# Patch embedding with image rows on other partitions, and every group of images in two halves

**Profile.** One profiled execution on the slowest core, in us unless ns is written; L12 is line 12 of the kernel. 1 busy time (PEld: TensorE's weight loads), 2 busy tenths in 40 slices (PEclk: granted clock), 3 DMA queues, 4 the chain that ended last, 5 costly groups with the idle time before them and its releaser, 6 DMA issues.

```text
span 501.6 us, 5449 instructions
## 1 busy us (share of the span) xinstructions
PE 395.4 (79%) x1673; PEld 268.0 (53%) x1673; DVE 363.1 (72%) x731; ACT 285.7 (57%) x501; POOL 137.4 (27%) x181
## 2 busy tenths in 40 slices
PE   2795295999789898968665498991798899888994
PEld 2574142444334446846333398991576577666753
DVE  2882574884959579669778522378999899999986
ACT  1494584985979699768988800031346352544321
POOL 6000000000000016021332000048454476656756
PEclk9799598899899999985777689997599899999998
DMA  7969999979998893380000019530000000000001
GB/s 248 229 172 222 238 224 233 227 208 228 222 221 230 221 235 157 120 128 0 1 1 0 1 23 145 99 71 4 1 0 2 21 2 21 22 22 21 2 22 45
DMA packets 78099, 53.79 MB, mean 107 GB/s; under 512 B 29254, under 2 KB 77078, under 8 KB 77846
## 3 DMA queue, kind: packets, MB, share of 16 engines
q1 hardware_dynamic: 77126, 52.92, 44.4%
q10 hardware_dynamic: 944, 0.53, 0.4%
HBM read 51.11 MB, written 5.47 MB: 113 GB/s over the span
## 4 chain that ended last, share of the span: by engine, by line
DVE 28%; SPq 25%; PE 18%; ACT 12%; issue 10%; DMA 4%; POOL 1%; DVEq 0%; POOLq 0%; ACTq 0%
SPq L261 23%; DVE arena L834 10%; PE ps L1583 6%; PE ps L1492 5%; ACT ring L1180 5%; ACT arena L1225 5%; DVE arena L1387 2%; DMA arena<-toeplitz_copies 2%; PE ps L1000 2%; SPq L284 2%; DMA toeplitz_rows<-arena 2%; PE ps L1002 1%; PE ps L1001 1%; DVE arena L796 1%; DVE arena L715 1%
## 5 line engine op out<-in xcount | busy, mean ns | idle before, releaser
L1492 PE MATMUL ps<-ring,w_patch 128*128 128x512 f32 (+1 forms) x420 | 155.6, 529 | 30.5 <-ACT ring L1180 28.7
L1180 ACT ACTIVATE ring<-arena 32x512 f32<-32x512 f32 (+1 forms) x150 | 146.8, 978 | 38.9 <-issue 34.1
L1492 PEld LDWEIGHTS ps<-ring,w_patch 128*128 128x128 f32 x420 | 81.5, 198 | 104.6 <-issue 80.6
L1332 DVE COPY ring<-arena 84x1536 f32<-84x1536 f32 (+1 forms) x70 | 89.0, 1352 | 51.5 <-DMA arena<-in_x_dram 46.2
L834 DVE COPY_PREDICATED arena<-arena,ps 128x512 f32<-128x512 int32 x99 | 72.1, 733 | 7.8 <-ACT arena L664 0.7
L1000 PE MATMUL ps<-w_hi,ring_hi 128*128 128x512 f32 x132 | 59.7, 452 | 7.3 <-DVE arena L834 7.3
L1112 POOL MEMSET arena<- 64x1024 f32 x8 | 9.7, 1252 | 178.1 <-ACT ring L1180 178.0
L664 ACT ACTIVATE arena<-ps,arena 128x128 f32<-128x128 f32 x132 | 37.5, 367 | 29.2 <-PE ps L1002 29.0
L1002 PE MATMUL ps<-w_hi,ring_lo 128*128 128x512 f32 x132 | 53.5, 405 | 0.0
L1001 PE MATMUL ps<-w_lo,ring_hi 128*128 128x512 f32 x132 | 53.3, 404 | 0.0
L1225 ACT ACTIVATE arena<-ps,stat 64x192 f32<-64x192 f32 x80 | 47.9, 599 | 7.9 <-DVE stat L1374 7.1
(11 more groups left out here) (168 smaller groups left out, 496.9 us busy)
## 6 DMA issues: line engine op xcount, KB each, us to landing
arena<-in_x_dram SPq DMA_DIRECT2D x192, 196.0 KB
arena<-toeplitz_copies SPq DMA_DIRECT2D x48, 128.0 KB, 3.8
toeplitz_copies<-toeplitz_rows SPq DMA_DIRECT2D x1, 3072.0 KB
out_dram<-h SPq DMA_DIRECT2D x14, 128.0 KB, 2.4
arena<-in_L_tok_W_dram SPq DMA_DIRECT2D x1, 1176.0 KB, 6.6
con<-in_constants_dram SPq DMA_DIRECT2D x1, 297.5 KB, 3.0
arena<-in_L_attn_W_proj_dram ACTq DMA_DIRECT2D x1, 256.0 KB, 6.8
arena<-in_L_attn_W_filt_dram ACTq DMA_DIRECT2D x1, 192.0 KB, 7.0
```

The costliest lines, as they stand in the source:

```text
L1180: return act.activation(to, src, ACT.Copy)
L1332: dve.tensor_copy(ring_columns(n, t1 - t0), main_columns(g, t0, t1, p)).then_inc(mains_ready, 1)
L1492: ins = pe.matmul(ps[:, g % 2, t0:t1], w_patch[:, p, q], ring[:, n % RING, q, 0:t1 - t0], start=(p == 0 and q == 0), stop=(p == NPC - 1 an ...
```

**Starting point.**

- median of 3 runs: 504.43 us (503.84 to 505.76)
- profiled execution: its own time: 503.41 us
- its span in the trace: 501.6 us
- busy in the span: PE, DVE, ACT, POOL: 79%, 72%, 57%, 27%
- image loads: DMAs, KB each: 192, 196.0
- mean granted TensorE clock: 0.897
- first image DMA issued, last one issued: 1.7 us, 184.4 us

**Reference program.**

```python
patches = X.reshape(B, C, 8, 28, 8, 28)                    # B = 64, C = 3
patches = patches.transpose(0, 2, 4, 1, 3, 5).reshape(B, 64, C * 28 * 28)
tokens = jnp.einsum('bpi,hi->bph', patches, W) + b         # HID = 128
h = concatenate([class_token, tokens], 1) * pos_embed
h = h + long_convolution(layernorm(h))                     # 3 stages of FFT products
h = h + mixture_of_experts(layernorm(h))                   # 16 experts, top 1, limited capacity
```

**Change tried.**

- Image rows: channel 2 goes to partitions 0 to 27 with one DMA for each image, as before in size. Channels 0 and 1 each take two DMAs for each image, one for the even and one for the odd rows of a patch, 14 rows each, onto partitions 32+2c+u, and from there in steps of 4 up to 87. Partitions 28 to 31 hold zeros, which a small DMA from the constants writes once for each slot. The copies and the weights cover 88 partitions where they covered 84, and the weights are sorted to match, with 4 instructions on VectorE where there was 1.
- Units: every group is worked through as two halves of 256 tokens. The ring has 8 pieces of half the size.
- Slots: SyncE waits and loads for each half of a slot, where it waited for the whole group g-2 to be copied.

```diff
+TOP = 88
+GAP = slice(PATCH, P // 4)
-RING = 4
+RING = 8
-UNITS = [(g, a, b) for g in range(NG) for a, b in (((0, HT), (HT, GT)) if g in (0, NG - 1) else ((0, GT),))]
+UNITS = [(g, a, a + HT) for g in range(NG) for a in (0, HT)]
-        ring = sb("ring", [P, RING, PQ, GT])
+        ring = sb("ring", [P, RING, PQ, HT])
-        def load_images(eng, g, slot):
-            for i in range(GI):
+        def load_images(eng, g, slot, half):
+            for i in range(half * GI // 2, (half + 1) * GI // 2):
                 for c in range(C):
-                    eng.dma_start(
-                        x_raw[c:ROWS:C, slot, i * XI:(i + 1) * XI].rearrange("p (h w) -> p h w", h=NP),
-                        x_src[g * GI + i, c]).then_inc(images_loaded[slot][2 * i // GI], 16)
+                    to = x_raw[:, slot, i * XI:(i + 1) * XI].rearrange("p (h w) -> p h w", h=NP)
+                    if c == C - 1:
+                        eng.dma_start(to[0:PATCH], x_src[g * GI + i, c]).then_inc(images_loaded[slot][half], 16)
+                        continue
+                    for u in range(2):
+                        eng.dma_start(to[P // 4 + 2 * c + u:TOP:4], x_src[g * GI + i, c, u:PATCH:2]
+                                      ).then_inc(images_loaded[slot][half], 16)
+        def zero_gap(eng, slot):
+            z = CONST_COLS["even_before"][0]
+            zeros = bass.AP(consts.tensor, offset=consts.offset + HV * CONSTS.shape[1] + z,
+                            ap=[[CONSTS.shape[1], GAP.stop - GAP.start], [0, XG // IMG], [1, IMG]])
+            eng.dma_start(x_raw[GAP, slot].rearrange("p (n w) -> p n w", w=IMG), zeros).then_inc(images_loaded[slot][0], 16)
-            return x_chunk[0:ROWS, g % 2, t0:t1, p * PQ:(p + 1) * PQ]
+            return x_chunk[0:TOP, g % 2, t0:t1, p * PQ:(p + 1) * PQ]
             for g in range(2, NG):
-                copied = units_until(g - 2) * NPC
-                sp.wait_ge(mains_ready, copied)
-                sp.wait_ge(extras_by_scalar, extras_before(copied, False))
-                sp.wait_ge(extras_by_vector, extras_before(copied, True))
-                load_images(sp, g, g % 2)
+                for half in range(2):
+                    copied = (units_until(g - 3) + half + 1) * NPC
+                    sp.wait_ge(mains_ready, copied)
+                    sp.wait_ge(extras_by_scalar, extras_before(copied, False))
+                    sp.wait_ge(extras_by_vector, extras_before(copied, True))
+                    load_images(sp, g, g % 2, half)
...
-            dve.tensor_copy(w_rows.rearrange("p (r c j) -> p r c j", c=C, j=PATCH),
-                            w_raw.rearrange("p (c r j) -> p r c j", c=C, j=PATCH)).then_inc(patch_rows_ordered, 1)
+            dve.memset(w_view[:, GAP], 0.0).then_inc(patch_rows_ordered, 1)
+            dve.tensor_copy(w_view[:, 0:PATCH], w_raw[:, (C - 1) * PATCH * PATCH:].rearrange("p (r j) -> p r j", j=PATCH)
+                            ).then_inc(patch_rows_ordered, 1)
+            for c in range(C - 1):
+                dve.tensor_copy(
+                    w_view[:, P // 4:TOP].rearrange("p (e n) j -> p e n j", n=4)[:, :, 2 * c:2 * c + 2],
+                    w_raw[:, c * PATCH * PATCH:(c + 1) * PATCH * PATCH].rearrange("p (e u j) -> p e u j", u=2, j=PATCH)
+                    ).then_inc(patch_rows_ordered, 1)
```

More of the change, by code:

```diff
@@ L157, in build @@
         f_rows = arena[:, a0:a0 + ST * RHO].rearrange("p (i r) -> p i r", i=ST); a0 += ST * RHO
-        w_rows = arena[:, a0:a0 + ROWS * PATCH]; a0 += ROWS * PATCH
+        w_rows = arena[:, a0:a0 + TOP * PATCH]; a0 += TOP * PATCH
         assert a0 <= 2 * XG
@@ L255, in turned_columns @@
             return ps[:, b % WT_BANKS, :].rearrange("p (k f) -> p k f", f=HID)
-        def load_images(eng, g, slot):
-            for i in range(GI):
+        def load_images(eng, g, slot, half):
+            for i in range(half * GI // 2, (half + 1) * GI // 2):
                 for c in range(C):
-                    eng.dma_start(
-                        x_raw[c:ROWS:C, slot, i * XI:(i + 1) * XI].rearrange("p (h w) -> p h w", h=NP),
-                        x_src[g * GI + i, c]).then_inc(images_loaded[slot][2 * i // GI], 16)
-        X_LOADED = GI // 2 * C * 16
+                    to = x_raw[:, slot, i * XI:(i + 1) * XI].rearrange("p (h w) -> p h w", h=NP)
[10 more added lines that the diff above has]
+            eng.dma_start(x_raw[GAP, slot].rearrange("p (n w) -> p n w", w=IMG), zeros).then_inc(images_loaded[slot][0], 16)
+        X_LOADED = GI // 2 * (2 * C - 1) * 16
+        GAP_ZEROED = 16
         def banks_of(n):
@@ L295, in chunk_rows @@
         def chunk_rows(q):
-            return min(P // 4, ROWS - q * (P // 4))
+            return min(P // 4, TOP - q * (P // 4))
         def by_vector_too(p):
@@ L308, in wait_for_images @@
             for half in range(t0 // HT, t1 // HT):
-                eng.wait_ge(images_loaded[g % 2][half], (g // 2 + 1) * X_LOADED)
+                eng.wait_ge(images_loaded[g % 2][half], (g // 2 + 1) * X_LOADED + (GAP_ZEROED if half == 0 else 0))
         def main_columns(g, t0, t1, p):
-            return x_chunk[0:ROWS, g % 2, t0:t1, p * PQ:(p + 1) * PQ]
+            return x_chunk[0:TOP, g % 2, t0:t1, p * PQ:(p + 1) * PQ]
         def ring_columns(n, w):
-            return ring[0:ROWS, n % RING, :, 0:w].rearrange("p q t -> p t q")
+            return ring[0:TOP, n % RING, :, 0:w].rearrange("p q t -> p t q")
         def extra(eng_copy, n, g, t0, t1, p, ready):
@@ L1062, in _ @@
             sp.dma_start(w_raw, tok_w).then_inc(patch_weights_loaded, 16)
-            load_images(sp, 0, 0)
+            zero_gap(sp, 0)
+            for half in range(2):
+                load_images(sp, 0, 0, half)
             sp.wait_ge(prepared_by_scalar, A_F)
@@ L1072, in _ @@
             sp.wait_ge(toeplitz_rows_stored, 16)
-            load_images(sp, 1, 1)
+            zero_gap(sp, 1)
+            for half in range(2):
+                load_images(sp, 1, 1, half)
             sp.dma_start(ew_raw.rearrange("p (e d) -> p e d", e=E), expert_w.rearrange("e f d -> f e d")).then_inc(expert_weights_loaded, 16)
@@ L1160, in _ @@
                 act.wait_ge(patch_weights_turned, b + 1)
-                act.activation(w_columns[0:ROWS, b * CK:(b + 1) * CK], turned_columns(b)[0:ROWS], ACT.Copy
+                act.activation(w_columns[0:TOP, b * CK:(b + 1) * CK], turned_columns(b)[0:TOP], ACT.Copy
                                ).then_inc(patch_weights_by_scalar, 1)
@@ L1191, in _ @@
                     extra(copy, n, g, t0, t1, p, extras_by_scalar)
-                if g == NG - 2:
+                if (g, t1) == (NG - 2, GT):
                     expert_weights_high_parts()
@@ L1278, in _ @@
                 dve.wait_ge(patch_weights_turned, b + 1)
-                dve.tensor_copy(w_columns[0:ROWS, b * CK:(b + 1) * CK], turned_columns(b)[0:ROWS]).then_inc(patch_weights_by_vector, 1)
+                dve.tensor_copy(w_columns[0:TOP, b * CK:(b + 1) * CK], turned_columns(b)[0:TOP]).then_inc(patch_weights_by_vector, 1)
             for b in (5, 6):
@@ L1283, in _ @@
                 if k0:
-                    dve.tensor_copy(w_columns[0:ROWS, b * CK:MAIN], turned_columns(b)[0:ROWS, 0:k0]).then_inc(patch_weights_by_vector, 1)
+                    dve.tensor_copy(w_columns[0:TOP, b * CK:MAIN], turned_columns(b)[0:TOP, 0:k0]).then_inc(patch_weights_by_vector, 1)
                 p0 = b * CK + k0 - MAIN
@@ L1452, in _ @@
             pe.wait_ge(constants_loaded, 16)
-            pe.wait_ge(patch_rows_ordered, 1)
+            pe.wait_ge(patch_rows_ordered, 1 + C)
             for b in range(NCK):
@@ L1458, in _ @@
                 for k in range(CK):
-                    ins = pe.transpose(ps[0:ROWS, b % WT_BANKS, k * HID:(k + 1) * HID], w_view[:, :, b * CK + k], ident)
+                    ins = pe.transpose(ps[0:TOP, b % WT_BANKS, k * HID:(k + 1) * HID], w_view[:, :, b * CK + k], ident)
                 ins.then_inc(patch_weights_turned, 1)
```

**Outcome.** The kernel now needs 16.3% more time.

| | before | after |
|---|---|---|
| median | 504.13 us (501.15 to 505.76, 4 runs) | 585.21 us (583.66 to 587.17, 4 runs) |
| span of the profiled execution | 501.6 us | 583.7 us |
| its own time | 503.41 us | 585.54 us |
| SyncE done with issuing images | 185.2 us | 278.0 us |
| last tokens made (VectorE's last write of `h` in the image stage) | 211.8 us | 294.6 us |

The kernel became slower: a ratio of 1.163, with a 95% interval of 1.159 to 1.167. All of it lies in the image stage. A time for a kernel here is the median of its fast runs; only the last kernel of the experiments had slow ones, over 1.5% above its fastest run, and its time over all runs is given beside.

The account below looks back on a forecast made before the run. It took SyncE's issuing of image DMAs to set the image stage's pace, with DMA engines nearly full. It summed 504 + 109 + 2 - 5 - 10 = 600 us and predicted 599 us, range 500 to 611 us.

Parts of the forecast that it names:

- the price put on the 64 unsplit DMAs: Image stage, SyncE: channel 2's DMAs were priced like all 320 issues, at 0.853 us each.
- The pace of the stage before is that of the issues, 0.853 us apart: Image stage, kernel before: SyncE's issuing itself, not a full queue, spaces a group's 24 DMAs 0.853 us apart.
- A DMA of 14 rows costs as much to issue as one of 28: Image stage, SyncE: issue cost doesn't follow size, so half-size DMAs still cost 0.853 us each.
- an issue of 0.63 us as for Toeplitz blocks (553 us): Image stage: half DMAs issue in 0.63 + 0.04 us, the stage takes 226 us; no chance of its own given.
- of 0.42 us as for the weights (498 us): Image stage: cheap half-DMA issues add 9 us, finer halves return 15; faster by over 0.5% had chance 0.19.
- All 320 issues at 0.853 us, +109 us: Image stage, SyncE: issuing the images takes 273 us instead of 164, adding 109 us to the path setting the end.
- Two fills of partitions 28 to 31, +2 us: Image stage: the two DMAs filling the partition gap add about 2 us.
- Waits for image slots, -5 us: Image stage, SyncE: the 4.9 us it waited for slots are given back.
- End of the stage, -10 us: End of image stage: about 10 us given back, as only half a group remains to copy after the last image.
- Copies in halves hide behind the loads: Image stage: copies in halves, about 20 us a group, hide behind loads of 34 us.

Follow-up runs that it names:

- the last kernel of the experiments: Kernel after with channels 0 and 1 in one 28-row DMA each, on every second partition, and without the two fills: 501.47 us, 504.63 us over all 10 runs.

**Why the prediction was right in direction and near in size.**

The cause of the slowdown is the number of DMAs that SyncE issues: 320 for 192, with a cost per issue that didn't fall with the size. With that split put into the kernel before, and nothing else, the time rose from 503.1 to 591.8 us. With 28 rows in one DMA again in the kernel after (channels 0 and 1 on every second partition), it fell from 585.2 to 514.4 us. The prediction was 599 us and the time 585.2 us; the step that was off in size is the price put on the 64 unsplit DMAs.

- **The pace of the stage before is that of the issues, 0.853 us apart.** Right. The prediction argued from issues that had this spacing although nothing lay ahead of them. The trace of the kernel before bears it out: from 30 to 32 us, where these issues begin, the DMA engines stood at a share of 0.02 and 6 GB/s. What the trace could not show was how near the next limit was. With all rows on adjacent partitions (an issue 0.42 us out of an empty queue) the stage ran at 209 to 216 GB/s and the kernel took 518.75 us. With channels 0 and 1 on every second partition it ran at 214 to 246 GB/s from 80 us on, the best stretches with ScalarE 19.54 of 20 us busy. So the transfers and the copies are a next limit within a tenth of the 232 GB/s that the old issues had fed; how fast transfers onto the old partitions could go was not tried.
- **A DMA of 14 rows costs as much to issue as one of 28.** Right for the 256 half DMAs: 0.811 us at the median, against 0.810 before. The two other cases of the prediction, an issue of 0.63 us as for Toeplitz blocks (553 us) or of 0.42 us as for the weights (498 us), did not occur.
- **All 320 issues at 0.853 us, +109 us.** This is the term that was mis-sized. The 64 DMAs of channel 2 were counted as unchanged, but with adjacent partitions they took 0.555 us, 0.60 us with the step to the next: 64 x 0.25 = 16 us less. By that the term is +93 us.
- **Two fills of partitions 28 to 31, +2 us.** Too little. Leaving them out gained 6 to 8 us. The prediction gave no working for its 2 us; after each fill the traffic fell below 130 GB/s, mostly to 76 to 90, for 7.5 to 10 us, and issues behind it took longer.
- **Waits for image slots, -5 us.** Right: the wait fell from 4.9 to 0.6 us. SyncE also waited less for the Toeplitz rows (2.7 for 6.8 us), which the prediction had left out. By luck the two together, 8.4 us, are about what the fills cost, so the last issue came 92.8 us later, as the corrected term alone would have it.
- **End of the stage, -10 us.** Right: 16.6 us for 26.5 us from the last issue to the last tokens. The halves as such are a gain, 495.2 us for 503.1 us with them alone.
- **Copies in halves hide behind the loads.** Right: in the kernel after VectorE and ScalarE were 9.13 and 12.99 us busy in 20 us of the stage, and the DMA share was 0.53.

With +93 us for the issues, the fills and the two shorter waits about level, and -10 us at the end, the sum is 504 + 93 - 10 = 587 us, against 585.2 us measured.

The Trainium skill (Perfetto Trace Analysis, "What 'DMA-bound' means") counts an issuing engine whose track is solid DMA slices as a limit of its own, apart from the DMA engines. By that rule the trace agrees: SyncE issues without a pause while the DMA share is 0.53. The run with all rows on adjacent partitions shows that a solid track isn't enough to tell: there SyncE issued as solidly, its issues had grown from 0.42 to 0.87 us, and the DMA share was 0.99.

**What to carry to other kernels.**

Where a queue issues without pause, count the DMAs and price each by the issue rows of the trace; halving a transfer doubles that bill unless a row shows that the smaller form is cheaper. Then look at the next limit before paying for relief: here the forms with cheaper issues ran at 209 to 246 GB/s, where the dearer issues had fed 232. Price a helper DMA by how long it slows the stream behind it, not by its issue or its bytes alone.

**What the runs showed of the hardware.**

- In these runs the cost of an issue followed the pattern of the partitions, not the rows or bytes: 28 rows on every third partition 0.81 us, 14 rows on every fourth or sixth 0.81 us, 28 rows on every second 0.81 us at the least, 28 rows on adjacent ones 0.42 us out of an empty queue, and 0.55 us between two stepped ones. Stepping isn't the whole of it: the Toeplitz blocks, on every fourth partition, were issued in 0.63 us.
- A full queue seems to show as longer issues, not as a wait: with all rows on adjacent partitions the 0.42 us grew to 0.85 us and more while the DMA share was 0.99, and no wait of SyncE stands in the trace for it.
- The DMA share is a sum over packets and can pass 1 (1.03 at 226 GB/s in the run with steps of two and no fills), so the 0.97 of the kernel before left open whether the engines or the issues were the limit.
- A fill of 224 KB on four partitions, 256 packets of 896 bytes, was followed by 7.5 to 10 us at mostly 76 to 90 GB/s. The small packets on the profile's pages tell how many engines each DMA used: from before to after there are 1800 more under 512 bytes, which is 128 DMAs more at 14 each, and 2 fills at 4 each.

```profile
DMA packets 80415, 54.31 MB, mean 93 GB/s; under 512 B 31054, under 2 KB 79390, under 8 KB 80158
```

The page of the kernel before has 29254 of these; with the split alone there are 31046, exactly 128 x 14 more. The Trainium skill (DMA: Bandwidth & Descriptors, "Why a DMA increments its semaphore by 16 and not by 1") says that a DMA from SyncE runs on the largest number of engines up to 16 that divides the slowest dimension on both sides, each of which posts its own semaphore write. By that rule 28 and 14 rows use 14 engines and a fill of four partitions uses 4, and the counts agree. So one might think that four engines held the other ten back. That is not shown, and the packets speak for more: with steps of two, 750 packets of 896 bytes between 7.5 and 17.5 us took over 120 ns (median 149 ns, against 56 ns with the halves alone), and the fill has only 256. So image packets were slowed as well. Whether the few engines, the same short source rows read over and over or the narrow target does it stays open.
